# Attention's v projected token-major for four key heads at once, at the entry into attention

**Profile.** The page is one execution under the profiler, slowest core; times in us unless marked ns, Lnnn a source line. Parts: engine busy times, 40 slices in busy tenths (PEclk is TensorE's granted clock), DMA queues, the critical chain, the costliest instruction groups (busy, mean ns, idle before and its releaser), DMA issues.

```text
span 1709.6 us, 30300 instructions
## 1 busy us (share of the span) xinstructions
PE 1606.2 (94%) x11260; PEld 1345.0 (79%) x11260; DVE 1175.9 (69%) x2023; ACT 790.8 (46%) x1453; POOL 744.7 (44%) x580
## 2 busy tenths in 40 slices
PE   5998999899899999999969989998998999999988
PEld 4887777798788888787958867777977888888878
DVE  4335888675777788877852358886757777777767
ACT  5334555455344444444643345554553444444445
POOL 1455444452234444554514544444522344555535
PEclk9999999999999999999989999999999999999999
DMA  2333000000254433441023330100002543344400
GB/s 80 108 110 123 19 38 1 1 11 15 80 181 129 128 124 124 130 134 35 20 68 109 109 123 20 38 1 1 11 20 81 185 125 124 124 134 131 132 26 25
DMA packets 60064, 135.71 MB, mean 79 GB/s; under 512 B 8128, under 2 KB 12736, under 8 KB 59408
## 3 DMA queue, kind: packets, MB, share of 16 engines
q1 hardware_dynamic: 59920, 133.79, 24.2%
HBM read 130.81 MB, written 2.95 MB: 78 GB/s over the span
## 4 chain that ended last, share of the span: by engine, by line
PE 67%; DVE 11%; POOL 8%; issue 7%; ACT 5%; DMA 1%; SPq 0%; DVEq 0%; ACTq 0%; POOLq 0%
PE ps L596 31%; PE ps L657 5%; PE ps L978 4%; PE ps L1002 4%; PE ps L695 4%; PE ps L940 3%; POOL silu_g L486 3%; PE ps L1014 3%; POOL rb L499 2%; POOL fw_lo L468 2%; DVE hid L1463 2%; PE ps L633 2%; PE ps L989 2%; PE ps L835 2%; PE ps L816 2%
## 5 line engine op out<-in xcount | busy, mean ns | idle before, releaser
L596 PE MATMUL ps<-xnT_hi,w_in_hi 128*128 128x512 f32 x512 | 222.6, 435 | 0.0
L596 PE MATMUL ps<-xnT_lo,w_in_hi 128*128 128x512 f32 x512 | 203.6, 398 | 0.0
L596 PE MATMUL ps<-xnT_hi,w_in_lo 128*128 128x512 f32 x512 | 202.9, 396 | 0.0
L499 POOL TENSOR_TENSOR rb<-ra,rb 128x512 f32<-128x512 f32 x80 | 117.4, 1468 | 184.4 <-DVE rb L1700 184.1
L459 POOL TENSOR_TENSOR w_in_lo<-w_raw,w_in_hi 128x1024 fp32r<-128x1024 f32 x32 | 84.3, 2634 | 230.4 <-ACT w_in_hi L1060 230.4
L1825 DVE TENSOR_TENSOR_SCAN lmat<-dec,ident 128x512 f32<-128x512 f32 x128 | 160.5, 1294 | 0.0
L559 POOL TENSOR_TENSOR yt<-yg,sz 128x512 f32<-128x512 f32 x64 | 83.6, 1306 | 155.9 <-ACT sz L1381 148.9
L1463 DVE TENSOR_TENSOR hid<-ps,silu_g 128x512 f32<-128x512 f32 (+1 forms) x80 | 55.1, 688 | 140.0 <-POOL silu_g L486 105.2
L596 PE MATMUL ps<-xnT_hi,fw_hi 128*128 128x512 f32 x312 | 129.5, 415 | 20.5 <-issue 14.3
L468 POOL TENSOR_TENSOR fw_lo<-fw_raw,fw_hi 128x512 fp32r<-128x512 f32 (+1 forms) x56 | 60.7, 1087 | 173.6 <-ACT fw_hi L1090 115.4
L1847 DVE TENSOR_TENSOR mt<-ps,lmat 128x512 f32<-128x512 f32 x128 | 82.5, 686 | 65.0 <-PE ps L978 65.0
(11 more groups left out here) (202 smaller groups left out, 4665.9 us busy)
## 6 DMA issues: line engine op xcount, KB each, us to landing
dec<-dec_dram SPq DMA_DIRECT2D x64, 512.0 KB, 3.8
w_raw<-in_w_in SPq DMA_DIRECT2D x32, 512.0 KB, 4.8
wdec<-dec_dram SPq DMA_DIRECT2D x128, 128.0 KB, 3.8
pdec<-dec_dram SPq DMA_DIRECT2D x128, 128.0 KB, 3.7
fw_raw<-in_fw SPq DMA_DIRECT2D x40, 384.0 KB, 3.2
w_raw<-in_w_qkv SPq DMA_DIRECT2D x8, 768.0 KB, 4.1
comb<-comb_dram SPq DMA_DIRECT2D x8, 512.0 KB, 3.9
w_out<-in_w_o SPq DMA_DIRECT2D x2, 2048.0 KB, 11.8
```

The lines of the kernel that those rows point to most:

```text
L499: nc.gpsimd.tensor_tensor(rb[:, k], ra[:, k], rb[:, k], ALU.add).then_inc(a_rot.sem, 1)
L596: mm = nc.tensor.matmul(out, left(l, k), right(r, k), start=(j == 0), stop=(j == len(steps) - 1))
```

**Starting point.**

| what | value |
|---|---|
| time, median of 3 runs | 1709.31 us (1706.76 to 1713.83) |
| span of the profiled execution (its own time; the page gives no other) | 1709.6 us |
| PE (TensorE matmuls) busy | 1606.2 us, 94% |
| DVE (VectorE) busy | 1175.9 us, 69% |
| ACT (ScalarE) busy | 790.8 us, 46% |
| POOL (GpSimd) busy | 744.7 us, 44% |
| mean granted TensorE clock | 0.984 of full speed |

**Task.**

```python
def _L0_attn_ref(x, Wq, Wk, Wv, Wo):        # x: (2, 1024, 256)
    H, KVH, HD = (16, 4, 128)
    q = (x @ Wq.T).reshape(bsz, seq_len, H, HD).transpose(0, 2, 1, 3)
    k = (x @ Wk.T).reshape(bsz, seq_len, KVH, HD).transpose(0, 2, 1, 3)
    v = (x @ Wv.T).reshape(bsz, seq_len, KVH, HD).transpose(0, 2, 1, 3)
    q = q * cos + _rotate_half(q) * sin
    k = k * cos + _rotate_half(k) * sin
...
    qf = jax.nn.elu(q) + 1.0
    kf = jax.nn.elu(k) + 1.0
...
    def step(carry, inp):
        state, z = carry
        q_s, k_s, v_s = inp
        state = state + k_s[..., :, None] * v_s[..., None, :]
        z = z + k_s
        num = jnp.einsum('bhe,bhed->bhd', q_s, state)
        den = jnp.einsum('bhe,bhe->bh', q_s, z)[..., None] + EPS
        return ((state, z), num / den)
...
x = L0_attn_x
xn = _layernorm(x, axis=-1)
s = _L0_attn_ref(xn, L0_attn_Wq, L0_attn_Wk, L0_attn_Wv, L0_attn_Wo)
g = _silu(_L0_ffn_ref(xn, ...))
x = x + s * g
```

**Change tried.** The weights of v come as one transfer ahead of the weights of k and q, and are split into high and low part in the middle of the feed-forward block. For each chunk of 128 tokens one projection makes v for all four key heads with the tokens on the partitions; ScalarE copies it straight into `v_tok`, which now holds four heads. The eight projections stand at the entry into attention, among the rotations of the first half head. The transposes and the copy to `vT` are gone. k and q keep weights per head, in three parts of two, two and one columns of 128. `y` is laid out by key head, so that the weights of v can lie in its place until the projections are done.

```diff
-                def v_turn(n, hf):
-                    u = 2 * n + hf
-                    pe.wait_ge(a_vT.sem, a_vT.done(u))
-                    pe.wait_ge(a_kv.sem, a_kv.done(2 * u - 1))
-                    for c in range(4):
-                        mm = nc.tensor.transpose(ps[:, 7, c * P:(c + 1) * P], vT[:, c * P:(c + 1) * P], ident4[:, 0:P])
-                    mm.then_inc(a_trv.sem, 1)
+                def v_project(c):
+
+                    if c == 0:
+                        pe.wait_ge(w_hi.sem, w_hi.done(split_v(b, KT - 1)))
+                        pe.wait_ge(w_split.sem, w_split.done(split_v(b, KT - 1)))
+                        pe.wait_ge(f_hid.sem, f_hid.done(unit(b, NF0 - 1, 1)))
+                    elif c == 4:
+                        pe.wait_ge(f_gate.sem, f_gate.done(b * (4 + NC) + 3))
+                    pe.wait_ge(a_v.sem, a_v.done(b * NC + c - 2))
+                    three_passes(ps[:, V_BANK[c], :], lambda l, k: xnT[l][:, k, c * P:(c + 1) * P],
+                                 lambda r, k: w_v[r][:, k, :]).then_inc(a_vp.sem, 1)
...
                 def att_update(n, c):
                     m = n * NC + c
                     if c % 4 == 0:
-                        pe.wait_ge(a_kv.sem, a_kv.done(2 * (2 * n + c // 4) + 1))
+                        pe.wait_ge(a_ktok.sem, a_ktok.done(2 * n + c // 4))
+                        pe.wait_ge(a_v.sem, a_v.done(b * NC + NC - 1))
...
                         att_score(n, c + 1)
                         if q_ahead:
-                            att_project(*nxt, 2)
+                            att_project(*nxt, 1)
                         att_update(n, c)
                         att_numerator(n, c)
                         if q_ahead:
-                            v_turn(*turn)
-                            att_project(*nxt, 3)
+                            att_project(*nxt, 2)
...
                 att_project(b * KVH, 0, 0, 0)
                 att_project(b * KVH, 0, 0, 1)
                 down(b, NF0 - 1, 0, False, True)
-                att_project(b * KVH, 0, 0, 2)
+                v_project(0)
                 down(b, NF0 - 1, 1, False, True)
-                for t in range(3, REP + 2):
+                for t in range(2, ROT):
                     att_project(b * KVH, 0, 0, t)
-                pe.wait_ge(f_gate.sem, f_gate.done(b * (4 + NC) + 3))
-                v_turn(b * KVH, 0)
+                    v_project(t - 1)
+                v_project(4)
+                k_turn(b * KVH, 0)
                 att_project(b * KVH, 0, 1, 0)
-                k_turn(b * KVH, 0)
-                att_project(b * KVH, 0, 1, 1)
+                v_project(5)
                 att_score(b * KVH, 0)
+                v_project(6)
+                v_project(7)
...
-                def v_copy(n, hf):
+                def v_copy(c):
+                    act.wait_ge(a_vp.sem, a_vp.done(b * NC + c))
+                    nc.scalar.activation(v_tok[:, c, :, 0:P], ps[:, V_BANK[c], :].rearrange("p (i e) -> p i e", e=P), ACT.Copy).then_inc(a_v.sem, 1)
...
-                v_copy(b * KVH, 0)
                 gate_copy(0)
                 rope_act(b * KVH, 0, 0)
+                v_copy(0)
                 gate_copy(1)
                 for r in range(1, ROT):
+                    if r > 1:
+                        v_copy(r - 1)
                     rope_act(b * KVH, 0, r)
-                    if r == 3:
-                        v_tok_copy(b * KVH, 0)
+                v_copy(4)
                 k_tok_copy(b * KVH, 0)
+                v_copy(5)
                 rope_act(b * KVH, 1, 0)
-                v_copy(b * KVH, 1)
+                v_copy(6)
+                v_copy(7)
```

More of the change, by code:

```diff
@@ L36 @@
 ROT = REP + 1
-QKV = (REP + 2) * P
+KQ = (REP + 1) * P
 NE = 8
@@ L63 @@
 CONSTS = 9
-RAWS = KVH + HP
+RAWS = 1 + KVH + HP
 EARLY_NORM = 6
@@ L67, with split_v, split_kq @@
 PARTS = 3
-def split_qkv(b, i, part):
-    return b * (PARTS * KVH + HP) + PARTS * i + part
+PART = ((0, 2), (2, 4), (4, 5))
+V_BANK = (2, 3, 2, 3, 4, 5, 6, 5)
+def split_v(b, k):
+    return b * (KT + PARTS * KVH + HP) + k
+def split_kq(b, i, part):
+    return split_v(b, KT) + PARTS * i + part
 def split_ssm(b, h):
-    return b * (PARTS * KVH + HP) + PARTS * KVH + h
+    return split_kq(b, KVH, 0) + h
 def expert_rows(tile):
@@ L155, in build @@
         w_out = fixed("w_out", [P, NT, DM])
-        w_raw = fixed("w_raw", [P, KT * QKV])
+        w_raw = fixed("w_raw", [P, KT * KQ])
         s_dn = fixed("s_dn", [P, DM])
@@ L197, in build @@
         done, shared = group()
-        y = shared("y", [P, NC, INNER])
+        y = shared("y", [P, KVH, NC, REP * P])
         y_bytes_end = nc.sbuf_base
@@ L210, in build @@
         comb_T = shared("comb_T", [NE, T])
[L211 to L218, removed]
-        assert nc.sbuf_base <= y_bytes_end
+        inner, over = group()
+        w_v = [over(f"w_v_{s}", [P, KT, KVH * P], F32R) for s in ("hi", "lo")]
+        assert nc.sbuf_base <= y_bytes_end
+        inner.close()
+        inner, over = group()
+        combine = over("combine", [P, NC, NE])
+        rt_l = over("rt_l", [P, NC, NE])
+        rt_T = over("rt_T", [NE, T])
+        rt_m = over("rt_m", [P, NC])
+        rt_s = over("rt_s", [P, NC])
+        rt_gt = over("rt_gt", [P, NC * NE, NE])
+        rt_eq = over("rt_eq", [P, NC * NE, NE])
+        rt_rank = over("rt_rank", [P, NC * NE])
+        assert nc.sbuf_base <= y_bytes_end
+        inner.close()
         done.close()
@@ L223, in build @@
         done, shared = group()
-        w_qkv = [shared(f"w_qkv_{s}", [P, KT, QKV], F32R) for s in ("hi", "lo")]
+        w_kq = [shared(f"w_kq_{s}", [P, KT, KQ], F32R) for s in ("hi", "lo")]
         cos = shared("cos", [P, T])
         sin = shared("sin", [P, T])
-        v_tok = shared("v_tok", [P, NC, P + 1])
-        vT = shared("vT", [P, HALF])
+        v_tok = shared("v_tok", [P, NC, KVH, P + 1])
         ra = shared("ra", [P, 2, HALF])
@@ L324, in build @@
         a_neg = event("a_neg", "act")
-        a_vT, a_trk, a_trv, a_kv = event("a_vT", "act"), event("a_trk", "pe"), event("a_trv", "pe"), event("a_kv", "act")
+        a_vp, a_v = event("a_vp", "pe"), event("a_v", "act")
+        a_trk, a_ktok = event("a_trk", "pe"), event("a_ktok", "act")
         a_sc, a_mt, a_up, a_st = event("a_sc", "pe"), event("a_mt", "dve"), event("a_up", "pe"), event("a_st", "dve")
@@ L350, in state_index @@
             return u // 2 * STATES + min(4 * (u % 2) + j, STATES - 1)
-        def proj_bank(u, t):
-            return t if u % (2 * KVH) == 0 and t in (2, 3) else t % 2
         def start(eng, owner):
@@ L405, in _ @@
                             sp.dma_start(comb[p0:p1, e % 2, :], comb_dram[row:row + 1, :].broadcast_to([p1 - p0, T])).then_inc(comb_in[e % 2], 16)
+                    if k == 8:
+                        weights(split_v(b, 0), a["w_v"], KT * KVH * P)
                 for i in range(0, KVH):
@@ L410, in _ @@
                         sp.dma_start(w_out[:], a["w_o"]).then_inc(w_out_in, 16)
-                    weights(split_qkv(b, i, 0), a["w_qkv"][bass.ds(i, 1)].rearrange("g p c -> p (g c)"), KT * QKV)
+                    weights(split_kq(b, i, 0), a["w_kq"][bass.ds(i, 1)].rearrange("g p c -> p (g c)"), KT * KQ)
                 for k in range(2):
@@ L474, in _, with v_lo, kq_lo @@
                 raw = w_raw[:].rearrange("p (k c) -> p k c", k=KT)
-                def qkv_lo(i, part):
-                    cols = slice(part * 2 * P, (part + 1) * 2 * P)
-                    split_lo(split_qkv(b, i, part), w_qkv[1][:, :, cols], raw[:, :, cols], w_qkv[0][:, :, cols])
+                def v_lo(k):
+                    split_lo(split_v(b, k), w_v[1][:, k, :], w_raw[:, k * KVH * P:(k + 1) * KVH * P], w_v[0][:, k, :])
+                def kq_lo(i, part):
+                    cols = slice(PART[part][0] * P, PART[part][1] * P)
+                    split_lo(split_kq(b, i, part), w_kq[1][:, :, cols], raw[:, :, cols], w_kq[0][:, :, cols])
                 for x, (k, hf) in enumerate(ORDER):
@@ L489, in _ @@
                     elif x > 1:
-                        qkv_lo(0, hf)
-                qkv_lo(0, 2)
-                nc.gpsimd.memset(v_tok[:, :, P:P + 1], 1.0)
+                        kq_lo(0, hf)
+                    if x in (18, 19):
+                        v_lo(x - 18)
+                kq_lo(0, 2)
+                nc.gpsimd.memset(v_tok[:, :, :, P:P + 1], 1.0)
                 def att_rotate(n, hf, r):
@@ L506, in att_head @@
                                 if r == ROT - 1 and not last and hf == 0:
-                                    qkv_lo(i + 1, 0)
+                                    kq_lo(i + 1, 0)
                                 att_rotate(n + hf, 1 - hf, r)
@@ L510, in att_head @@
                             for part in range(1, PARTS):
-                                qkv_lo(i + 1, part)
+                                kq_lo(i + 1, part)
                         if not last:
@@ L524, in normalised @@
```

(94 more changed lines are left out.)

**Predicted.** TensorE, busy 20.37 of 21.00 us, was taken to bound the half heads. Per batch 9 us gained there less 1.5 at the entry gave 7.5, 15 for both: 1694 us, range 1682 to 1706.

**Effect.** New time over old: 1.0035, so close to no change.

The changed kernel takes 1716.85 us (median of 12 runs, 1713.3 to 1721.66), the kernel before 1712.34 us on the same chip: a ratio of 1.0035, with a 95% interval of 1.0021 to 1.0048. The ratios of this document are taken over the single runs and are not those of the medians, which lie 4.5 us apart here. By its ratio the changed kernel is slower by about 6 us, where 15 us less were forecast.

The account below looks back on a forecast made before the run.

Parts of the forecast that it names:

- four fifths of its relief: Half heads: of 11.4 us less TensorE work per batch, four fifths come through as time saved, 9 us.
- The 17.5 us taken as the level at which VectorE takes over: Half heads of about 21.6 us: TensorE's loss is gained until VectorE's work of some 17.5 us takes over.
- the entry would grow by 1 to 2 us per batch: Entry into attention: its end is set by the rotations, so it grows by only 1 to 2 us.
- The reason named for it: Entry into attention: the first head's update now waits for ScalarE to copy the last two token chunks.
- Six more projections were to cost 8.9 us: Entry into attention: six more projections, 8.9 us, with 6.0 us of idle time and a lower-clock part to take them.
- 1.48 us per projection and 0.36 us per set of transposes: Half heads, per batch: six v projections leave (8.9 us) and seven sets of four transposes (2.5 us), 11.4 us together.
- the sum: Per batch: 9 us gained in the half heads, less 1.5 at the entry, gives 7.5; 15 for both batches.
- The way named for the other side: VectorE and rotations already pace half heads: only 2 us back per batch, entry grows 8.5 us, time about 1722 us.

**Why the prediction was wrong.**

- Main cause. The forecast took TensorE as the bound of the half heads because it was busy 20.4 of 21 us in one of them, and let four fifths of its relief through, 9 us per batch. Almost nothing came through: six half heads took 128.56 us before and 128.05 after, although TensorE's busy time in them fell from 123.66 to 114.66 us. VectorE's waits for TensorE, 15.5 us, fell to 1.5; its waits for the rotation of k and q rose from 3.5 to 14.1, and its busy time rose from 107.44 to 110.94. VectorE runs its steps in their order, and the last step of k's rotation stands 1 us of work behind the products that start the rotation on GpSimd and ScalarE. Before, VectorE waited for a score of TensorE at that place, and k's rotation went on meanwhile; with the score earlier it waits for the rotation instead. With that one step put later, the changed kernel fell to a ratio of 0.9972 to the kernel before, with half heads of 20.05 instead of 21.34 us; the same edit in the kernel before gave 1.001 and no shorter half head. That shows the place of this step in VectorE's order to be what held the changed kernel's half heads, and to hold them only since the change. It is not the wait alone: of the 7.7 us saved in six half heads 3.1 were VectorE's idle time, and 4.6 its busy time, as fewer of q's last steps ran into GpSimd's sums.
- The bound itself was misread. With VectorE's sine products cut from two to one, in a single run that leaves out the exchange of the halves, the half heads of the kernel before fell from 21.43 to 20.21 us with TensorE busy all the time. So 20.2 us was TensorE's own length, and VectorE already had a part in the 21.4. The 17.5 us taken as the level at which VectorE takes over was its busy time alone; the waits between its steps belong to it.
- That the entry would grow by 1 to 2 us per batch was right in size: 2.0 and 1.8 us from the first projection to the first update. The reason named for it, that this update waits for ScalarE's copy of the last token chunks, was not seen: the update started with no idle time before it. Six more projections were to cost 8.9 us; idle time took 3.5 and 4.2 us of it, and the granted clock in the entry was higher too, 0.94 and 1.00 instead of 0.82 and 0.94.
- That TensorE would lose 1.48 us per projection and 0.36 us per set of transposes was near: that is 11.0 us in six half heads, and its busy time in them fell by 9.0.
- Left out of the sum: the split of v's weights in the middle of the feed-forward block. Two GpSimd subtractions of 1.29 us, in a chain with 0.13 us of slack, left TensorE idle for 2.29 us in each batch. In the profile of the changed kernel a stretch at the lower clock followed in both batches, and the end of the block took 3.9 and 4.0 us longer; where none followed, in other profiles with the same split, it took 2.5 longer. With that half of the split on VectorE the gap was 0.70 us and the ratio 1.0026 instead of 1.0035; two such instructions alone, added to the kernel before, made a gap of 1.79 us, and 0.1% in time. The gap is shown, and by the traces it costs 5 to 8 us in the two batches; how much of the measured 6 us it is stays open, as the times moved by 0.1% only and their intervals overlap.
- The way named for the other side had VectorE and the rotations hold the half heads, and that is what happened in them. Its time, about 1722 us, came within 5 us of the measured one by luck: it had the entry grow by 8.5 us per batch, where 1.9 were measured, and had nothing for the feed-forward block, which took 4.2 and 2.8 us more.

VectorE's longer busy time has one source: the last step of q's rotation took 1.13 us on the mean instead of 0.94, while the products from PSUM stayed at 0.68 to 0.69. Alone, the step takes 0.69 us; begun while GpSimd was at the sum of another rotation, it took 1.4 to 1.8, and that was the case for 12 of 24 steps instead of 6. The Trainium skill, "SBUF — State Buffer", section "Who interferes with whom", says that a VectorE instruction with two SBUF inputs contends with a GpSimd instruction that reads SBUF; the trace agrees, as that step has two inputs in SBUF and the products have one.

**What to carry to other kernels.**

Before an engine is relieved, list what the next engine waits for in that stage and ask what will end those waits when the first one is gone: waits for the relieved engine can hide a latency that is just as long. Count an in-order engine's level as its busy time plus the waits between its own steps, and look at its order of work before the change. And work moved to a "free" place belongs on an engine with slack in that chain; here 1.29 us on GpSimd became an idle TensorE, while the page showed GpSimd at 44%.

**What the runs showed of the hardware.**

- The same gap of 2.29 us on TensorE was followed by the lower clock in the changed kernel (matmuls of 512 columns 0.43 us apart, granted clock 0.70 on the mean of the 5 us from 122) and by none in the run with the last step of k's rotation put later, where the matmuls behind the gap stayed 0.23 us apart. So its price was 2.5 or 3.9 to 4.0 us from batch to batch. The Trainium skill, "TensorE: Matmul & The Clock Gate", section "Wait — 56ns, not 53.3ns?", has 426.7 ns for 512 columns at 1.2 GHz, which the trace bears out, and 215.7 ns at 2.4 GHz, where this kernel's float32 parts measured 233 ns; for this kernel the measurement decides.
- GpSimd's subtraction of 128x512 took 1.29 us from two buffers into a rounded one, and 1.04 us with one constant as both inputs.
- In the six half heads of both kernels, whichever of two overlapping instructions began first kept its length. A sum that GpSimd began 0.05 us after the last step of q's rotation on VectorE took 1.77 to 1.79 us, and the step 0.69. A step begun 0.04 to 0.38 us after the sum took 1.4 to 1.8 us, and the sum 1.26 to 1.30.
